# Reordering the setup and the staging of the second sequence in an attention and dense sandwich kernel

**Profile.** One profiled execution on the slowest core, in us unless ns is written; L12 is line 12 of the kernel. 1 busy time (PEld: TensorE's weight loads), 2 busy tenths in 40 slices (PEclk: granted clock), 3 DMA queues, 4 the chain that ended last, 5 costly groups with the idle time before them and its releaser, 6 DMA issues.

```text
span 1686.7 us, 21590 instructions; the slowest of 8 cores (1669.7 to 1686.7 us)
## 1 busy us (share of the span) xinstructions
PE 1544.2 (92%) x7244; PEld 714.8 (42%) x7360; DVE 827.4 (49%) x1604; ACT 437.4 (26%) x814; POOL 345.7 (20%) x283
## 2 busy tenths in 40 slices
PE   7994788999999999999989599999999999999992
PEld 3441234444444454444433244344444444444441
DVE  4442464422224655665775464422133656756664
ACT  4441244222211211212232244322211211212111
POOL 0111581052020101110121382052010011101111
PEclk9997799999999999999999799999999999999997
DMA  8488668611242433435486768811334334444232
GB/s 239 87 250 239 171 170 216 175 51 63 100 151 60 77 106 91 102 80 133 127 194 173 174 171 203 189 59 54 107 117 107 72 87 102 87 109 102 72 86 63
DMA packets 226557, 211.66 MB, mean 125 GB/s; under 512 B 176528, under 2 KB 176528, under 8 KB 226448
## 3 DMA queue, kind: packets, MB, share of 16 engines
q1 hardware_dynamic: 198112, 133.19, 33.1%
q10 hardware_dynamic: 19264, 44.05, 8.4%
q0 software_dynamic: 9072, 33.03, 6.4%
HBM read 122.16 MB, written 45.09 MB: 99 GB/s over the span
## 4 chain that ended last, share of the span: by engine, by line
PE 64%; DVE 10%; DMA 10%; issue 6%; ACT 5%; SPq 3%; POOL 2%; ACTq 0%; DVEq 0%; POOLq 0%
PE ps L835 7%; PE ps L834 7%; PE ps L836 6%; PE ps L856 5%; PE ps L857 5%; PE ps L855 5%; PE ps L869 5%; PE ps L793 4%; PE ps L794 4%; PE ps L795 4%; PE ps L817 3%; PE ps L819 3%; PE ps L815 3%; DMA ko<-ln 2%; DMA vst<-wv 2%
## 5 line engine op out<-in xcount | busy, mean ns | idle before, releaser
L835 PE MATMUL ps<-kg,qb 128*128 128x512 bf16 (+3 forms) x640 | 219.2, 347 | 0.7
L834 PE MATMUL ps<-kg,qb 128*128 128x512 bf16 (+3 forms) x626 | 213.9, 346 | 0.8
L836 PE MATMUL ps<-kg,qb 128*128 128x512 bf16 (+3 forms) x626 | 213.6, 346 | 0.0
L738 POOL TENSOR_TENSOR yy<-xc,yy 128x1024 f32<-128x1024 f32 x31 | 72.9, 2353 | 675.4 <-ACT yy L1038 675.4
L856 PE MATMUL ps<-v,pt 128*128 128x512 bf16 x540 | 204.7, 379 | 1.3
L857 PE MATMUL ps<-v,pt 128*128 128x512 bf16 x530 | 200.9, 379 | 0.2
L855 PE MATMUL ps<-v,pt 128*128 128x512 bf16 x520 | 197.1, 379 | 0.6
L869 PE MATMUL ps<-wfb,qt 128*128 128x512 bf16 x501 | 122.2, 396 | 33.7 <-DMA qt<-qn 32.8
L925 ACT ACTIVATE stc<-stc,c 128x1 f32<-128x1 f32 x96 | 28.2, 294 | 399.8 <-DVE stc L1251 209.0
L1165 DVE TENSOR_TENSOR kg<-ps,kg 128x512 bf16<-128x512 f32 x64 | 43.6, 687 | 151.0 <-ACT kg L971 151.0
L817 PE MATMUL ps<-ring,v 128*128 128x512 bf16 x252 | 96.1, 381 | 12.4 <-DVE kg L1165 8.1
(11 more groups left out here) (172 smaller groups left out, 2752.2 us busy)
## 6 DMA issues: line engine op xcount, KB each, us to landing
ring<-wv_s ACTq DMA_DIRECT2D x56, 512.0 KB, 4.5
qb<-q_s SPq DMA_DIRECT2D x32, 512.0 KB, 4.4
xc<-x POOLq DMA_DIRECT2D x32, 512.0 KB, 4.6
out<-yy POOLq DMA_DIRECT2D x31, 512.0 KB, 5.3
xin<-x SPq DMA_DIRECT2D x28, 512.0 KB, 5.3
ring<-h_s ACTq DMA_DIRECT2D x28, 512.0 KB, 4.6
wv_s<-vso SPq DMA_DIRECT2D x4, 1792.0 KB, 10.7
q_s<-ko SPq DMA_DIRECT2D x12, 512.0 KB, 4.4
```

Of the source, the lines that this page charges most:

```text
L738: GP.tensor_tensor(yy, xc[i % 2], yy, ALU.add).then_inc(g_o, 1)
L834: T.matmul(ps[:, 0:w], qh, kh, start=(j == 0), stop=False)
L835: T.matmul(ps[:, 0:w], qh, kl, start=False, stop=False)
L836: t = T.matmul(ps[:, 0:w], ql, kh, start=False, stop=(j == EC - 1 and k + 1 < len(ws)))
```

**Timings so far.**

| | core 4, the slowest |
|---|---|
| profiled execution | 1687.7 us |
| span of the profile | 1686.7 us |
| TensorE (PE) matmuls | 1544.2 us, 92% |
| VectorE (DVE) | 827.4 us, 49% |
| ScalarE (ACT) | 437.4 us, 26% |
| GpSimd (POOL) | 345.7 us, 20% |
| DMA, mean over the span | 125 GB/s |
| mean granted TensorE clock | 0.965 |

**Reference program.**

```
# x: (16, 2048, 1024) float32; WQ, WK, WV: 1024x1024; w_int8: 1024x1024
def attn(x):
    q, k, v = x @ WQ.T, x @ WK.T, x @ WV.T            # per sequence
    scores = (q @ k.T) * 1024 ** -0.5
    masked = where(tril(scores) == 0, -inf, scores)
    return softmax(masked) @ v
def ffn(x):                                            # dense layer
    x = x * rsqrt(mean(x * x, -1) + 1e-6)
    scale = 127.0 / clip(max(abs(x), -1), 1e-5)
    x_q = clip(round(x * scale), -128, 127) / scale
    return x_q @ (w_int8 * weight_scale).T + bias
x = x + layernorm(attn(layernorm(x)))
x = x + layernorm(ffn(layernorm(x)))
```

**Modification.** In the setup, chunks 0 and 1 are normalised before the first H unit is evicted; two value-weight parts are staged under the H product and two under the key product (before: one and three); the stores of chunks 0 to 7 to `q_s` move to units 7 to 11 of the key product; the loads of the scale and the bias come after the first chunks. For the second sequence, chunks 0 to 7 (before: 0 to 3) are loaded and normalised in chunks 12 to 15 of `v`, which the last tiles no longer read; 4 and 5 are prepared under the last tiles, and GpSimd makes the low parts of six chunks (before: four). ScalarE issues the ring refills ahead of the evictions beside them, and the copies of `copy_first` are spread over four units in the second sequence. The number of matmuls is the same.

```diff
...
         return t.rearrange("p h a c -> p (h a c)")
     def up(s, m):
-        return s > 0 and m < 4
+        return s > 0 and m < 8
     def x_buf(s, m):
         return flat(v[:, 12 + m % 2]).bitcast(F32) if up(s, m) else xin[m % 2]
...
         return len(pieces(i)) if i < NCH else 0
-    NORM_AT = {7: 0, 8: 1, 10: 2, 11: 3, 13: 4, 14: 5}
-    WV_AT, WV_KG = {12: 0}, {0: 1, 3: 2, 6: 3}
-    STAT_AT = [{0: 6, 2: 7, 8: 8, 12: 9}, {0: 5, 2: 6, 3: 7, 8: 8, 12: 9}]
-    HIGH_AT = [{1: 6, 3: 7, 9: 8, 13: 9}, {0: 4, 1: 5, 3: 6, 4: 7, 9: 8, 13: 9}]
+    STAT_H = {-1: [0, 1], 8: [2, 3], 11: [4, 5]}
+    NORM_H = {-1: [0, 1], 8: [2], 9: [3], 11: [4], 12: [5]}
+    WV_H, WV_KG = {7: 0, 13: 1}, {1: 2, 6: 3}
+    STAT_AT = [{0: 6, 1: 7, 9: 8, 12: 9}, {0: 7, 8: 8, 12: 9}]
+    HIGH_AT = [{0: 6, 2: 7, 10: 8, 13: 9}, {1: 6, 2: 7, 9: 8, 13: 9}]
+    SPILL_AT = {7: [0, 1], 8: [2, 3], 10: [4, 5], 11: [6, 7]}
     CHUNK_UNDER = {k: 10 + k for k in range(6)}
...
         return 32 * s + 16 * G
     N_TAIL = 3
+    N_GP = 6
     def kg_units(G):
...
     def wait_lo(eng, s, m):
-        if up(s, m):
-            eng.wait_ge(g_lo, 4 * (s - 1) + m + 1)
+        if s and m < N_GP:
+            eng.wait_ge(g_lo, N_GP * (s - 1) + m + 1)
         else:
-            eng.wait_ge(v_lo, s * NCH + m + 1 - 4 * s)
+            eng.wait_ge(v_lo, s * NCH + m + 1 - N_GP * s)
     def wait_lt(eng, s, m):
...
         def load_x(s, m):
             n = s * NCH + m
-            if up(s, m):
-                if m >= 2:
-                    wait_lo(SY, s, m - 2)
-                else:
-                    wait_full(SY, "AV", s - 1, NCH - 4, 1)
-            elif s and m in (4, 5):
+            if m >= 2:
+                wait_lo(SY, s, m - 2)
+            elif s:
+                wait_full(SY, "AV", s - 1, NCH - 4, 1)
+            if s and m in (8, 9):
                 wait_full(SY, "SC", s - 1, NCH - 1, len(pieces(NCH - 1)) - 1)
-            elif m >= 2:
-                wait_lo(SY, s, m - 2)
             c = ORD[m]
             ld(x_buf(s, m), x_d[s, c * 128:(c + 1) * 128, :], x_in[n % 2])
...
                 if d >= 2:
                     SY.wait_ge(v_w, 2 * (d - 2) + k + 1)
                 ld(wst[b], w_d[d * 128:(d + 1) * 128, :], w_in[b])
-        ld(ws_bc, ws_d.partition_broadcast(128), c_in)
-        ld(bias_bc, bias_d.partition_broadcast(128), c_in)
         load_x(0, 0)
         load_x(0, 1)
...
                hs_out[half])
         stage_wv(0)
-        transpose(0, 0)
-        load_x(0, 2)
-        transpose(0, 1)
-        load_x(0, 3)
-        transpose(0, 2)
-        load_x(0, 4)
-        transpose(0, 3)
-        load_x(0, 5)
+        ld(ws_bc, ws_d.partition_broadcast(128), c_in)
+        ld(bias_bc, bias_d.partition_broadcast(128), c_in)
+        for m in range(2):
+            transpose(0, m)
+            load_x(0, m + 2)
+        spill_h(0)
+        stage_wv(1)
         spill_wv(0)
-        stage_wv(1)
-        spill_h(0)
-        spill(0, 0)
-        spill(0, 1)
-        transpose(0, 4)
-        load_x(0, 6)
-        spill(0, 2)
-        spill(0, 3)
-        transpose(0, 5)
-        load_x(0, 7)
-        spill(0, 4)
+        for m in range(2, 4):
+            transpose(0, m)
+            load_x(0, m + 2)
         for n in range(4):
             load_ring(n)
+        load_x(0, 6)
+        load_x(0, 7)
+        stage_wv(2)
+        spill_wv(1)
+        transpose(0, 4)
+        transpose(0, 5)
         spill_h(1)
         def prepare(s, m):
-            if m > 4:
-                spill(s, m - 1)
             transpose(s, m)
             if m + 2 < NCH:
                 load_x(s, m + 2)
+            if s or m > 8:
+                spill(s, m - 1)
         for s in range(NSEQ):
-            for w in range(N_TAIL if s else 0, 2 * EC):
+            for w, (h, e) in enumerate(kg_units(0)):
+                if s and w < N_TAIL:
+                    continue
                 if s and w == N_TAIL:
-                    prepare(s, 4)
-                    prepare(s, 5)
+                    prepare(s, 6)
+                    prepare(s, 7)
                 if w in HIGH_AT[min(s, 1)]:
                     prepare(s, HIGH_AT[min(s, 1)][w])
                 if s == 0 and w in WV_KG:
-                    spill_wv(WV_KG[w])
                     if WV_KG[w] < 3:
                         stage_wv(WV_KG[w] + 1)
+                    spill_wv(WV_KG[w])
+                if s == 0 and w in SPILL_AT:
+                    wait_full(SY, "KG", 0, 0, h, e)
+                    for m in SPILL_AT[w]:
+                        spill(0, m)
             for k in CHUNK_UNDER:
                 prepare(s, CHUNK_UNDER[k])
...
                     spill(s + 1, 0)
                     spill(s + 1, 1)
                     transpose(s + 1, 3)
+                    load_x(s + 1, 5)
                     spill(s + 1, 2)
                 if nxt and i == NCH:
                     for e in range(H_UP, EC):
...
                     load_x(s + 1, 2)
                 if nxt and i == NCH - 2:
                     transpose(s + 1, 2)
+                    load_x(s + 1, 4)
                 if nxt and i == NCH - 1:
-                    load_x(s + 1, 4)
-                    load_x(s + 1, 5)
+                    transpose(s + 1, 4)
+                    load_x(s + 1, 6)
                     spill(s + 1, 3)
+                    transpose(s + 1, 5)
+                    load_x(s + 1, 7)
+                    spill(s + 1, 4)
         for h in range(2):
...
             t1, t2, t3, t4 = [tf[:, (n + q) % 3] for q in range(4)]
             if n:
                 GP.wait_ge(v_tl, n - 1)
+            if s and g == 0 and c == 0:
+                wait_full(GP, "AV", s - 1, NCH - 1, 1)
             GP.tensor_tensor(t1, b12[:, 0], b11[:, 0], ALU.subtract)
             then(GP.tensor_tensor(t2, b12[:, 1], b11[:, 1], ALU.subtract))
             GP.tensor_tensor(t1, t1, t2, ALU.add).then_inc(g_t, 1)
...
                 GP.dma_start(out=out_d[s, TAU[i] * 128:(TAU[i] + 1) * 128, :],
                             in_=yy).then_inc(o_out, 16)
                 if s + 1 < NSEQ:
-                    for c in {NCH - 5: (0, 1), NCH - 4: (2, 3)}.get(i, ()):
+                    for c in {NCH - 5: (0, 1), NCH - 4: (2, 3),
+                              NCH - 3: (4, 5)}.get(i, ()):
                         GP.wait_ge(a_hi, (s + 1) * NCH + c + 1)
...
             if g and w == 0:
                 wait_spilled(SC, s, 7)
             wait_full(SC, *key)
-            SC.copy(kg[:, e, 2 * g + h, 0], PS[bank[key]]).then_inc(a_kg, 1)
             if g == 0 and key in item:
                 refill(*key)
             if g and h:
                 refill("KG", s, 1, 0, e)
+            SC.copy(kg[:, e, 2 * g + h, 0], PS[bank[key]]).then_inc(a_kg, 1)
             for i in sums_at(g, w):
                 sum_hi(s, g, i)
             if s == 0 and g == 0 and w in WV_KG:
...
             _, _, _, _, how, out = PROD[k]
             key = ("V", s, g, k, c)
             parts, words = c_out(g, out, c)
+            if c == 3:
+                wait_full(SC, *key)
+                for r in range(2):
+                    refill("V", s, g, k, r)
             if how == "keep":
                 wait_full(SC, *key)
                 if k == 0:
...
             else:
                 wait_full(SC, *key)
                 SC.copy(parts[:, 0], PS[bank[key]]).then_inc(a_vh, 1)
-            if c == 3:
-                for r in range(2):
-                    refill("V", s, g, k, r)
         def stat_1(s, i):
...
         for d in range(EC):
             for k in range(2):
                 w_hi(d, k)
-        for n in range(16):
-            h_hi(n)
-            if n in WV_AT:
-                wv_hi(WV_AT[n])
-            if n in NORM_AT:
-                norm(0, NORM_AT[n])
+        for n in range(-1, 16):
+            if n >= 0:
+                h_hi(n)
+            if n in WV_H:
+                wv_hi(WV_H[n])
+            for m in NORM_H.get(n, []):
+                norm(0, m)
         for s in range(NSEQ):
             for g in range(2):
                 for h, e in kg_units(g)[N_TAIL if s and not g else 0:]:
...
                     kg_step(s + 1, 0, 0, 0)
                 if nxt and i in (NCH - 3, NCH - 2):
                     norm(s + 1, 1 + 2 * (i - NCH + 3))
+                if nxt and i == NCH - 1:
+                    norm(s + 1, 4)
+                    norm(s + 1, 5)
                 if nxt and i == NCH:
                     kg_step(s + 1, 0, 0, 1)
...
             V.wait_ge(a_th, n + 1)
             V.tensor_tensor(t[:, 1], tf[:, n % 3], t[:, 0], ALU.subtract).then_inc(v_tl, 1)
-        def copy_first(s):
-            V.wait_ge(hs_out[0], 16)
-            V.wait_ge(hs_out[1], 16)
-            for c in range(4):
-                t = V.tensor_copy(flat(v[:, c]), flat(first_home(s)[:, c]))
-            t.then_inc(v_cp, 1)
+        def copy_first(s, c):
+            if c == 0:
+                V.wait_ge(hs_out[0], 16)
+                V.wait_ge(hs_out[1], 16)
```

(28 more changed lines are left out.)

**Outcome.** Change in run time: -4.6%.

The changed kernel takes 1605 us (1605.33 and 1605.23) against 1683.17, the median of the runs of before: ratio 0.9536, 95% interval 0.9505 to 0.9567, or 78 us less. That is faster than the 1627 us forecast, near the low end of its range. Executions in which the cores of one die ran at a lower granted clock than those of the other are left out of the comparisons (two of the four of the changed kernel, 1878 and 1899 us), and for the same reason the last two setup experiments, run on another chip whose cores 0 to 3 had a granted clock of 0.97 against 0.98 on the others, are read on cores 4 to 7 alone.

What follows compares the result with a forecast made beforehand. TensorE was taken to bound the kernel wherever it is fed. Setup 26 + 10 + 3 = 39 us and hand-over 16 us gave 1682 - 39 - 16 = 1627 us, range 1603 to 1656.

Steps and rivals of the forecast that it cites:

- TensorE's holes are what the change is worth: Whole kernel: TensorE bounds it wherever fed, so the gain is what leaves its idle stretches; no matmul goes away.
- the 25.9 us wait: Setup, before the key product's second half: TensorE waits for an odd chunk's transpose; expected to go nearly whole, 26 us.
- half of the 21.1 us behind it: Setup: of the 13.0 and 8.1 us waits for VectorE evictions, half expected to go, 10 us.
- the clock term of 3 us: Setup: TensorE restarts at a clock of 0.58, 28 matmuls taking 8.74 us instead of 6.1; 3 us expected back.
- the hand-over would give 16 us: Hand-over to the second sequence: 18.2 us transpose wait and some 2 us slow restart go, less 4 us given back.
- The 4 us that I let the dense product lose: Hand-over: more transposes and loads under the last attention tiles may give back 4 us.
- The strongest way to the other side: Transposes of chunks 4 and 5 and the eight late stores cause new delays; time 1692 us, slower given 0.05.
- both gaps: TensorE's idle stretches in the setup and at the hand-over, expected to give 39 and 16 us.
- the 18.2 us: Hand-over to the second sequence: TensorE's wait for a chunk transpose, expected to go.

Runs made afterwards that it cites:

- the last two setup experiments: Changed kernel with chunks 0 to 5 normalised late but the queue free: end 13.6 us later; with ring refills behind the evictions: 5.0 us later (cores 4 to 7).

**Why the prediction was right in its direction and range, and short by 22 us.**

The main cause of the gain is that the change fills the DMA engines while TensorE works on the first product, with more of the work of VectorE and ScalarE beside them, so that inputs and value weights are ready when the products after it need them. From 42 to 84 us the DMA rate went from 88 to 264 GB/s, 7.4 MB more, and VectorE was busy for 25.3 us of them instead of 17.6; TensorE's waits for a transposed chunk (25.9 us), for VectorE evictions behind the value-weight staging (13.0 and 8.1 us) and for ring loads (7.2 us) fell to 1.9 us up to the first scores. Those began at 409.0 instead of 473.4 us, 64.4 of the 82.4 us by which the profiled executions differ. The other 18.0 us came after them, most of it at the hand-over to the second sequence.

**That TensorE's holes are what the change is worth: right.** No matmul went away, and the time fell with the holes.

**That the 25.9 us wait would go nearly whole: right.** It went whole. In the kernel before, the late chunk stood behind a value-weight part whose load took 16.9 us. No single part of the change did it. With the chunk stores put back early, the kernel took 8 us more than the changed one and that wait was 5.7 us; with one value-weight part instead of two under the first product it took 18 us more; with the normalisation of the first six chunks put back late, 30 us more. On that last one I had credited only the loads and the normalisation. A transpose that waits for its chunk also holds up everything behind it in SyncE's order (35.4 us at one transpose), and when that was moved ahead of it the start of the scores came back by 9.1 of the 24.6 us lost on cores 4 to 7. With the late chunks on VectorE, TensorE then still waited 8.6 us for one eviction on core 4; how the other 15.5 us divide between VectorE and the DMA engines was not tried.

**That half of the 21.1 us behind it would stay: wrong, and the step that failed.** I reasoned that the last value parts still had to be loaded, split and stored and would now meet the late stores. They cost TensorE nothing that can be seen: all 21.1 us went, and what stands in their place is 1.9 us. Staging two parts under the first product leaves two for the key product, and putting the staging back to one and three brought 5.9 and 7.2 us of those waits back. That term was 10 us and should have been 19.

**Two terms were missing or too small.** The waits for ring loads, 2.9, 2.4 and 1.9 us, stood in the same list and were left out of the sum; ScalarE's issuing the refills ahead of its evictions was not priced, and undoing it alone cost 5.0 us on cores 4 to 7. The clock was put at 3 us, from one stretch of 20 us. With 25.9 + 21.1 + 7.2 - 1.9 = 52.3 us of waits gone, 12.1 of the 64.4 us are left for pace and for the short stalls that the list of waits does not hold. Most of that can be counted: from the first key product (96.5 us before, 95.2 after) to the first value product (235.1 and 178.1 us) TensorE has 384 matmuls in both kernels. They took 82.9 us at a granted clock of 1.0 after, and 138.6 us less the 47.0 of waits for the chunk and for VectorE, 91.6 us, at a mean granted clock of 0.83 before. That is 8.7 us, so the clock term of 3 us was too small as well. The remaining 3.4 us, 1.3 of them ahead of this stretch, were not assigned to a cause.

In that stretch after, a matmul of 128x512 took 82.9 / 384 = 0.216 us at the granted clock of 1.0. Behind the 25.9 us wait, where the granted clock was 0.50, these two started nine matmuls apart:

```profile
172.06 0.63 PE L795 MATMUL ps<-kg,ring 128*128 128x512 bf16 x1
...
175.90 0.63 PE L795 MATMUL ps<-kg,ring 128*128 128x512 bf16 x1
```

That is 3.84 / 9 = 0.427 us each. In the Trainium skill, "TensorE: Matmul & The Clock Gate", the section "Wait — 56ns, not 53.3ns?" gives 215.7 ns from start to start at 2.4 GHz and 426.7 ns at 1.2 GHz. This case's trace agrees on both (216 and 427 ns).

**That the hand-over would give 16 us: right in the sum.** With the hand-over put back alone the kernel took 17 us more, and the wait for the odd chunk stood again at 21.0 us on the slowest core. Two terms inside the 16 us were off and made up for each other. The 4 us that I let the dense product lose were 6.6 us, by the medians over eight cores (34.5 us without the new hand-over, 41.1 with it; on core 4 its waits were 44.1 us against 32.8 in the kernel before). And 6.5 us of waits for ring loads in the second sequence on core 4, which I had not counted here either, went away.

**The strongest way to the other side, that both gaps would only move, did not come.** The transposes of chunks 4 and 5 do stand ahead of the last dense tile's transpose and do wait for GpSimd, 9.3 us at the longest, and the dense product waited 10.3 us there; but the net of it is the 6.6 us above, and neither the 25.9 nor the 18.2 us came back elsewhere. Whether the order of the queue or the traffic makes the small transposes late there was not tried. The late stores held up nothing that TensorE needed: from the start of the first product to the scores it waited 1.9 us there.

One at a time, the four parts of the setup delay the scores by 6.4, 16.2, 24.6 and 4.0 us on cores 4 to 7, 51.2 of the 58.9 us gained there. The other 7.7 us appear only when several are undone together or belong to parts that were not undone, as the later loads of scale and bias; which, stays open.

**What to carry to other kernels.**

When one engine waits for data in a stretch where the DMA engines are full, look for the stretch ahead of it where they are idle, and ask what keeps the queue from using it: here it was an entry that waited, with ready work behind it. Price a crowded pipeline by what it frees and not by halves: here, once the transfers started early enough, all waits of the stretch went together, so the sum should have taken every row of the list of waits, the small ones too, and the slow pace behind each of them. A loss found by undoing one part alone is what that part adds to the others, and not what the old hole measured: the 25.9 us hole came back as 6.4 us at most on any core.

**What the runs showed of the hardware.**

I had not expected that the stall of one queue entry would empty the DMA engines so far: with 35.4 us of waiting at one transpose the rate from 42 to 84 us was 81 GB/s, against 264 with the same order of the queue and the chunks ready. The Trainium skill, "DMA: Bandwidth & Descriptors", section "Issuing engines are not separate DMA queues", says that DMAs of all issuing engines end up on the same 16 DMA engines and interleave. By that, extra queues add no bandwidth; here the engines were not short of bandwidth but of issued work, and reordering the one queue raised the rate to 184 GB/s.

Where the DMA engines were full, the same transfer took longer. The 1.8 MB store of a value-weight part took 23.6 us from issue to landing in the kernel before when it was issued at 127.8 us (DMA share 0.98 and 1.03 in the two stretches of 20 us from 120 us), and 8.7 to 12.1 us at its other three places there. Issuing took longer as well: one transpose of a chunk kept SyncE for 1.3 us at the shortest and 15.1 us at the longest in that kernel, and what stood behind it in the queue waited for that too.
